# Moving the preparation of the first sparse tile to earlier stages of a mixture-of-experts kernel

## The edit

The first tile has been prepared and multiplied behind unit 7's down stage, in a turn stage and an expert stage next to each other. Now its gate and up weights are split in a stage of their own, called ready, behind unit 8's gate stage; its tokens are turned behind unit 8's up stage; unit 7's down stage follows, and then the tile's expert stage. The other tiles keep their places. SyncE, which issues the loads, walks the same list.

```diff
             for kind, m in (("gate", n), ("up", n), ("down", n - 1)):
                 if m >= 0:
                     stages.append((kind, m))
-                if n == FIRST_TILE_AT - 1 and kind == "down":
-                    stages += [("turn", -1), ("expert", -1)]
-                    waiting = [(stage, i) for i in range(TILES) for stage in ("turn", "expert")]
+                if n == FIRST_TILE_AT - 1:
+                    if kind == "gate":
+                        stages.append(("ready", 0))
+                    elif kind == "up":
+                        stages.append(("turn", -1))
+                    else:
+                        stages.append(("expert", -1))
+                        waiting = [(stage, i) for i in range(TILES) for stage in ("turn", "expert")]
                 elif waiting:
                     stages.append(waiting.pop(0))
...
+                if stage == "ready":
+                    split_expert(0, 0)
+                    split_expert(0, 1)
                 if stage == "turn":
                     if n >= 0:
                         split_hT(n)
                     if n + 1 < TILES:
                         split_xe(n + 1)
-                        if n < 0:
-                            split_expert(0, 0)
-                        split_expert(n + 1, 1)
+                        if n >= 0:
+                            split_expert(n + 1, 1)
...
+                if stage == "ready":
+                    lower_expert(0, 0)
+                    lower_expert(0, 1)
                 if stage == "turn":
                     if n >= 0:
                         lower_hT(n)
                     if n + 1 < TILES:
                         lower_xe(n + 1)
-                        if n < 0:
-                            lower_expert(0, 0)
-                        lower_expert(n + 1, 1)
+                        if n >= 0:
+                            lower_expert(n + 1, 1)
```

## What the kernel has to compute

```python
x = layernorm(x + attention(x))
# feed-forward block
probs = softmax(x @ W_router.T)
rw, sel = top_k(probs, 2)
combine = zeros((T, E)).at[arange(T)[:, None], sel].add(rw)
shared_out = (silu_and_mul(x @ Ws_gate_up, I_SH) @ Ws_down) * sigmoid(x @ W_sgate.T)
gu = einsum('th,ehi->eti', x, We_gate_up)
eo = einsum('eti,eih->eth', silu_and_mul(gu, I_MOE), We_down)
sparse_out = einsum('eth,te->th', eo, combine)
x = layernorm(x + shared_out + sparse_out)
```

## Where the time went without the edit

| what | value |
|---|---|
| median of three runs | 1095.5 us (1093.05 to 1097.83) |
| profiled execution, own time | 1097.88 us |
| span of the profiled execution | 1096.1 us |
| TensorE matmul (PE) busy | 1039.7 us, 95% |
| VectorE (DVE) busy | 766.6 us, 70% |
| ScalarE (ACT) busy | 639.4 us, 58% |
| GpSimd (POOL) busy | 446.9 us, 41% |
| mean granted TensorE clock | 0.974 |
| cast of a half of a tile's gate and up weights (L971, ACT) | 1379 ns, 78 times |
| low half of the same (L1223, DVE) | 1624 ns, 78 times |

### Its profile

How to read it: one execution, slowest core, us unless ns; L and a number is a source line. 1 busy time by engine, 2 the same in 40 slices (tenths; PEclk the granted TensorE clock), 3 DMA queues, 4 the chain that set the end, 5 groups by cost and what they waited for, 6 DMA issues and landing times.

```text
span 1096.1 us, 19793 instructions
## 1 busy us (share of the span) xinstructions
PE 1039.7 (95%) x7116; PEld 855.9 (78%) x7116; DVE 766.6 (70%) x1165; ACT 639.4 (58%) x1301; POOL 446.9 (41%) x548
## 2 busy tenths in 40 slices
PE   4899999999999977999999999999999999999995
PEld 3677777777777754887888888888888888887884
DVE  4887777787877763874766677777676777674573
ACT  4566666666666654334566666666766666664353
POOL 4677887777788730001122222222222222221271
PEclk8899999999999986899999999999999999999998
DMA  5111111111111103356798999999999999995562
GB/s 203 32 50 33 32 32 31 32 47 47 31 31 32 31 30 109 119 185 214 229 270 245 242 276 260 262 256 262 252 280 258 256 266 258 264 238 135 157 196 90
DMA packets 121265, 171.88 MB, mean 157 GB/s; under 512 B 10144, under 2 KB 63776, under 8 KB 121088
## 3 DMA queue, kind: packets, MB, share of 16 engines
q1 hardware_dynamic: 112432, 150.16, 43.5%
q0 software_dynamic: 8736, 20.45, 11.5%
HBM read 151.97 MB, written 23.07 MB: 160 GB/s over the span
## 4 chain that ended last, share of the span: by engine, by line
PE 58%; DVE 1%; ACT 1%; issue 0%; DMA 0%; POOL 0%; ACTq 0%; POOLq 0%; DVEq 0%
PE up_ps L1349 4%; PE up_ps L1350 4%; PE up_ps L1351 4%; PE down_ps L1376 4%; PE down_ps L1375 4%; PE gate_ps L1349 4%; PE down_ps L1374 4%; PE gate_ps L1350 4%; PE gate_ps L1351 3%; PE e_up_ps L1400 3%; PE e_up_ps L1401 2%; PE e_up_ps L1402 2%; PE e_gate_ps L1409 2%; PE e_up_ps L1411 2%; PE e_up_ps L1409 2%; PE e_up_ps L1410 2%
## 5 line engine op out<-in xcount | busy, mean ns | idle before, releaser
L897 POOL DMA_INDIRECT sum_dram<-rows,target_i x39 | 62.7, 1608 | 367.0 <-ACT rows L997 367.0
L1223 DVE TENSOR_TENSOR e_lo<-e_raw,e_hi 128x1408 fp32r<-128x1408 f32 x78 | 126.6, 1624 | 47.5 <-ACT e_hi L971 47.5
L971 ACT CAST e_hi<-e_raw 128x1408 fp32r<-128x1408 f32 x78 | 107.5, 1379 | 55.4 <-PE e_up_ps L1411 55.4
L257 POOL TENSOR_TENSOR probT<-probT,masks 128x256 f32<-128x256 f32 x128 | 97.3, 781 | 67.5 <-DVE probT L434 67.4
L317 ACT ACTIVATE prob<-score_ps,nbias 128x256 f32<-128x256 f32 x256 | 119.6, 476 | 8.6 <-DVE nbias L413 8.5
L1228 DVE TENSOR_TENSOR ed_lo<-ed_raw,ed_hi 128x1024 fp32r<-128x1024 f32 x39 | 47.8, 1225 | 71.4 <-ACT ed_hi L979 71.4
L903 POOL DMA_INDIRECT rows<-x_dram,token_i x39 | 52.8, 1354 | 102.3 <-DVE target_i L1192 70.3
L325 ACT COPY probT<-probT_ps 128x512 f32<-128x512 f32 x64 | 37.5, 587 | 94.0 <-PE probT_ps L541 94.0
L413 DVE TENSOR_REDUCE nbias<-score_ps 128x2 f32<-128x512 f32 x128 | 88.5, 691 | 4.4
L507 PE MATMUL proj_ps<-wqkv_lo,xT_hi 128*128 128x512 f32 x180 | 79.3, 441 | 0.0
L541 PE MATMUL probT_ps<-ident,prob 128*128 128x128 f32 x512 | 72.1, 286 | 0.0
(11 more groups left out here) (230 smaller groups left out, 2985.0 us busy)
## 6 DMA issues: line engine op xcount, KB each, us to landing
e_raw<-in_We_gu SPq DMA_DIRECT2D x78, 704.0 KB, 5.8
ed_raw<-in_We_down SPq DMA_DIRECT2D x39, 512.0 KB, 5.3
raw_ring<-in_Ws_gu SPq DMA_DIRECT2D x58, 256.0 KB, 6.2
wd_raw<-in_Ws_down SPq DMA_DIRECT2D x44, 256.0 KB, 6.7
gu_raw<-in_Ws_gu SPq DMA_DIRECT2D x30, 256.0 KB, 6.1
ed_raw<-in_We_down SPq DMA_DIRECT2D x39, 192.0 KB, 6.6
xT_in<-in_xT SPq DMA_DIRECT2D x16, 256.0 KB, 2.8
x_in<-in_x SPq DMA_DIRECT2D x16, 256.0 KB, 3.3
```

Of the source, the lines that this page charges most:

```text
L257: nc.gpsimd.tensor_tensor(probT[:, heads, 2, :], probT[:, heads, 0, :], own_T.unsqueeze(1).to_broadcast([P, 2, P]), ALU.mult).then_inc(own ...
L971: nc.scalar.copy(e_hi[:, half * HK:(half + 1) * HK, :], raw_half(i, half)).then_inc(e_hi_made, 1)
L1223: nc.vector.tensor_tensor(e_lo[:, part, :], raw_half(i, half), e_hi[:, part, :].bitcast(FP32), ALU.subtract).then_inc(e_lo_made, 1)
```

## On the chip

Change in run time: -0.28%.

| | before | after |
|---|---|---|
| median, 11 runs each | 1095.65 us (1092.97 to 1097.83) | 1093.33 us (1091.83 to 1094.35) |
| ratio | 1 | 0.9972, 95% interval 0.9963 to 0.9981 |
| span of the profiled execution | 1096.1 us | 1090.2 us |
| mean granted TensorE clock | 0.974 | 0.980 |

What follows compares the result with a forecast made beforehand. TensorE's 4.34 us stand before the first sparse tile was taken as the bound; 1.9 us from a shorter wait plus 0.9 us, half the slow stretch, gave 2.8 us less: 1092.7 us, range 1089.0 to 1096.5.

Steps and rivals of the forecast that it cites:

- slow stretch: First sparse tile's 24 products behind the stand: about 1.8 us lost to slow pace; half, 0.9 us, counted as coming back.
- The gain is bounded by one stand: TensorE in front of the first sparse tile: its 4.34 us stand sets the end; nothing behind takes the saving back.
- The weights' data is there early enough: ScalarE's two casts of the tile's weights move to 513.05; a transfer issued behind theirs had landed by 509.24.
- A new wait replaces the old one: TensorE before the tile: waits 2.4 us for the tokens' low half on VectorE instead of 4.34 us, saving 1.9 us.
- The way to a slower kernel: Behind the tile: late multiply and ScalarE's casts delay transfers and next units; two 4 us stops give about 1101 us.

## Review

### Why the prediction held, and which of its terms was too small

The main cause: TensorE stood 2.14 us instead of 4.34 us in front of the first sparse tile, because the tile's weights are split and its tokens turned while TensorE still has products of the shared expert to do, and no slow stretch (products at a lower granted clock) followed the shorter stand. Together that is 3.8 us of local time, 2.20 from the stand and 1.64 from the tile's products (5.57 us to 3.93 us); the measured gain of the whole kernel is 3.1 us, 2.1 to 4.1 us. Most of the stand went by the turn's move: with that alone, the weights split behind the turn as before, TensorE stood 2.07 us and then 0.24 us. The forecast was 2.8 us less. Its time, 1092.7 us, is 0.6 us off the measured median, 1093.33, but that closeness is in part luck: the executions of the kernel before alone range from 1092.97 to 1097.83 us, and the traces show a larger sum than the forecast's.

- **The gain is bounded by one stand.** The forecast took TensorE to be full but for the stand in front of the tile, and the whole gain to be what happens there. It held: with the change, the time from the first product behind the tile (unit 9's gate) to the end is 568.0 us against 567.9 us, so what was gained there reached the end and nothing came back.
- **The weights' data is there early enough.** The forecast read that from the arrival of a later transfer. That a later one has landed does not by itself show it, but it held: the casts of the tile's weights follow unit 8's Silu at once (510.75), with no wait for a transfer.
- **A new wait replaces the old one.** The forecast laid out VectorE's queue one operation after another: two low halves of the weights, the late multiply, the next unit's low half, the hidden low half, and the tokens' low half last, with TensorE starting 2.4 us after it had come free. It was 2.14 us, and the releaser was the tokens' low half as forecast. (The forecast's own terms add up to an end at 520.5 us, not 520.6.) When one of the two weight halves was subtracted behind the tokens instead, the stand fell from 2.14 to 0.67 us. So VectorE's order sets most of what is left.
- **Whether the slow stretch is spared.** Here the term was too small for the profiled executions. The forecast put 1.8 us on the slow stretch and counted half of it, 0.9 us, without a row that decides whether a stand of 2.4 us would still bring it. All of it went, 1.64 us: the products took 3.93 us with the granted clock at 1.00. With 2.1 us of extra VectorE work that made the stand 4.20 us, the clock fell again, the products took 5.49 us and the kernel was as slow as before (ratio 0.9998, interval 0.9986 to 1.0011). The local sum was thus 3.8 us where 2.8 was forecast. Whether a stand of 2 us spares the slow stretch in every execution is not shown: in the attention part, which the change leaves alone, TensorE stands 2.40 to 2.41 us in all six traces, and the clock fell to 0.50 behind it in five of them and stayed at 1.00 in one.
- **Which of the two moves does it.** The forecast did not split the gain. With the turn alone moved ahead of the down products the stretch around the tile, from unit 8's first gate product to unit 9's, was 3.37 us shorter, with the weights' split alone moved 2.57 us, with both 3.77 us. With either one alone the products kept the full clock (behind stands of 2.07 and 3.39 us), and that part (1.6 us) is won only once; so the two gains do not add.
- **Not the earlier loads.** With the early split SyncE also issues the next tile's weights earlier, 6.6 us behind unit 8's first gate product (513.94) instead of 13.1 us (522.66). The changed kernel with 2.1 us of extra VectorE work kept the early loads and lost the whole gain, so they bring nothing that can be seen here.
- **The way to a slower kernel** was a late multiply that stops TensorE again behind the tile. The multiply of unit 8's hidden values did start 2.4 us behind the end of the up products instead of at once (515.24 against 512.8), and SyncE issued the next load of shared down weights 7.0 us behind unit 8's first gate product (514.37) instead of 3.2 us (512.78). But no wait of TensorE followed behind the tile: the down products next in line are those of the unit before, and from unit 9's gate to the end the time is the same.

### What to carry to other kernels

Work for a coming tile that is put ahead of time on a busy in-order engine also delays what stands behind it there: lay out the queue of that engine operation by operation, and see which low half comes last and which products cover it. Here one operation moved behind another took away 1.47 of the 2.14 us of wait that the change had left, and two moves that each bring most of the gain bring little more together. A stand of TensorE is to be priced with the stretch behind it: count the products after it and their granted clock, not the idle time alone. And since one stand of 2.4 us was followed by the lower clock in five executions and not in a sixth, that part of the price is not a fixed sum.

### What the runs showed of the hardware

Around the first tile the granted clock fell not during the stand but after TensorE had started again. Behind the stands of 4.34 us (the kernel before) and 4.20 us (the changed kernel with 2.1 us of extra VectorE work) the first products still came 0.16 to 0.27 us apart for about 0.6 us, then eleven or twelve came mostly 0.29 us apart, and then 0.16 us again. In the kernel before, by windows:

```profile
523.10:526.70 3.60, 3.60 (x14) 3.33 (x13) 2.66 (x3) 0.92 (x2) 0.00 (x0) 0.53 0.78 229
```

That is the lower of the two levels, 1.2 GHz of 2.4, but for its edges, and it matches the 0.52 of the kernel with the extra VectorE work.

The Trainium skill, "TensorE: Matmul & The Clock Gate", Part 1, has the clock of a lone busy core as a gate with two values, half and full, that opens with activity and closes after idle time. The traces agree with the two values (0.53 and 0.52 against 1.00). In front of the first tile they agree with the rest too: the clock stayed at 1.00 behind stands of 0.67, 2.07, 2.14 and 3.39 us and fell behind those of 4.20 and 4.34 us, each seen in one execution.

The length of a stand does not decide it alone, though. At the end of the attention part TensorE waits for a multiply on GpSimd in code that is the same in all six kernels. Windows of the stand, of the products just behind it and of those after them, in the kernel before:

```profile
403.79:406.20 2.41, 0.00 (x2) 0.03 (x2) 1.81 (x4) 2.04 (x8) 1.47 (x3) 1.00 0.11 40
406.20:407.00 0.80, 0.80 (x25) 0.60 (x25) 0.01 (x1) 0.48 (x3) 0.68 (x2) 1.00 0.00 0
407.40:413.80 6.40, 5.09 (x39) 3.57 (x37) 2.45 (x6) 2.25 (x4) 1.45 (x2) 0.50 0.12 44
```

The same in the kernel with the weights' split alone moved:

```profile
404.91:407.31 2.40, 0.00 (x1) 0.03 (x1) 1.80 (x4) 2.04 (x8) 1.46 (x3) 1.00 0.14 54
407.31:408.10 0.79, 0.79 (x24) 0.59 (x24) 0.00 (x0) 0.49 (x3) 0.68 (x2) 1.00 0.00 0
408.50:414.60 6.10, 2.81 (x39) 1.92 (x37) 2.73 (x6) 2.28 (x4) 1.41 (x2) 1.00 0.12 43
```

The same wait was followed by the lower clock in one execution and not in the other; the other four traces show the lower clock. The clock also fell with no stand at all: in the kernel before, it went from 1.00 to 0.50 near 437.9 us, while TensorE did 32 products of nine columns each without a gap (435.20 to 439.60). What sets the clock here besides the length of a stand stays open.
